# A batch's first four plain score products one batch earlier, in an attention interleave on one core

### What does this kernel compute?

```python
x = x + tanh(g_xattn[0]) * L0_xattn(layernorm(x), ctx, fside)        # softmax(q k^T + bias) v, then wo
x = x + tanh(g_ffn[0])   * L0_ffn(layernorm(x), ...)                 # top 2 of 8 experts, gelu
x = x + tanh(g_xattn[1]) * L1_xattn(layernorm(x), ctx, ctx, mask)    # softmax(q k^T / 4 + mask * -1e9) v
x = x + tanh(g_ffn[1])   * L1_ffn(layernorm(x), ...)                 # top 2 of 8 experts, silu gate, 256 -> 1024 -> 256
```

### What does the change do?

Every batch but the last still gets its 16 plain products. Heads 0 to 3 of batch n + 2 now come in steps 10 and 11 of batch n, two in each, and ahead of the values of batch n + 2 in step 10. Heads 4 to 15 of batch n + 1 come in steps 0 to 5 (before: all 16 in steps 0 to 7, but for the first batch of a layer, which already had 12). The transpose of the maxima comes at the end of step 7, not of step 8. The number of instructions is the same, and the keys of batch n + 2 stay in step 3 of batch n.

```diff
     for b in range(B):
         n = n0 + b
-        heads = [("SN", n + 1, h) for h in range(4 if b == 0 else 0, H)] if b + 1 < B else []
+        heads = [("SN", n + 1, h) for h in range(4, H)] if b + 1 < B else []
+        first = [("SN", n + 2, h) for h in range(4)] if b + 2 < B else []
         for u in range(UNITS):
             order.append(("ST", n, u))
             order += heads[:1]
             if u % 3 == 1 and u >= 4:
                 order += [("PV", n, v) for v in range(u - 4, u - 1)]
             order += heads[1:2]
             heads = heads[2:]
+            if u >= 10:
+                order += first[2 * u - 20:2 * u - 18]
             if b >= 1:
                 order += {2: [("O1", n - 1)], 6: [("O2", n - 1)], 9: [("O3", n - 1)]}.get(u, [])
             if b + 2 < B:
                 transposes, keys, values = context(n + 2)
                 order += {1: transposes, 3: keys, 10: values}.get(u, [])
-            if u == 8 and b + 1 < B:
+            if u == 7 and b + 1 < B:
                 order.append(("MT", n + 1))
         order += [("PV", n, v) for v in range(UNITS - 3, UNITS)] + [("OE", n)]
```

### Where does the old version spend its time?

The page is one execution under the profiler, slowest core; times in us unless marked ns, Lnnn a source line. Parts: engine busy times, 40 slices in busy tenths (PEclk is TensorE's granted clock), DMA queues, the critical chain, the costliest instruction groups (busy, mean ns, idle before and its releaser), DMA issues.

```text
span 794.6 us, 14547 instructions
## 1 busy us (share of the span) xinstructions
PE 615.3 (77%) x4623; PEld 497.6 (63%) x4623; DVE 517.7 (65%) x1356; ACT 397.9 (50%) x704; POOL 133.0 (17%) x138
## 2 busy tenths in 40 slices
PE   1647888888667995768899885245999999999940
PEld 0545777776546884557777763124888888888830
DVE  5457577766278777555777755654877777887622
ACT  1322777778625332134554553224676666677500
POOL 8222103111000000412233200170000000000034
PEclk9966999999657997779999997557999999999975
DMA  5432353331040020643643200058834614431013
GB/s 135 115 94 59 94 136 85 90 87 32 1 121 0 20 57 1 161 147 90 150 106 95 70 3 4 15 171 274 289 116 159 208 55 158 136 121 50 15 40 97
DMA packets 60300, 76.66 MB, mean 96 GB/s; under 512 B 9112, under 2 KB 54532, under 8 KB 60228
## 3 DMA queue, kind: packets, MB, share of 16 engines
q1 hardware_dynamic: 57156, 72.25, 32.2%
q0 software_dynamic: 3072, 3.49, 1.6%
HBM read 80.09 MB, written 7.83 MB: 111 GB/s over the span
## 4 chain that ended last, share of the span: by engine, by line
PE 55%; DVE 13%; issue 9%; ACT 8%; DMA 5%; POOL 5%; SPq 4%; DVEq 0%; ACTq 0%; POOLq 0%
PE bank L626 32%; PE bank L888 4%; SPq L385 4%; PE bank L739 3%; PE bank L752 3%; PE bank L716 3%; ACT pT L990 3%; DVE junk L1220 2%; PE bank L864 2%; POOL x_slots L598 2%; PE bank L873 2%; POOL yk L605 2%; PE bank L668 1%; DMA qm<-nm 1%; PE bank L761 1%
## 5 line engine op out<-in xcount | busy, mean ns | idle before, releaser
L1381 DVE TENSOR_TENSOR e_lo<-e_raw,e_hi 128x1024 fp32r<-128x1024 f32 x100 | 119.1, 1220 | 16.3 <-ACT e_hi L1040 16.2
L1040 ACT ACTIVATE e_hi<-e_raw 128x1024 fp32r<-128x1024 f32 x100 | 103.5, 1053 | 19.9 <-DMA e_raw<-in_L_ffn_W_dram 17.3
L716 PE MATMUL bank<-ks,qm 98*100 98x362 f32 x256 | 90.6, 399 | 8.5 <-DVE mx L1220 2.7
L739 PE MATMUL bank<-qm,ks 98*128 98x200 f32 (+1 forms) x384 | 80.2, 296 | 12.9 <-DMA qm<-nm 8.2
L995 ACT ACTIVATE pT<-bank,maskT 128x400 f32<-128x400 f32 (+1 forms) x96 | 56.0, 593 | 42.7 <-PE bank L739 41.7
L739 PEld LDWEIGHTS bank<-qm,ks 98*128 98x128 f32 (+1 forms) x384 | 63.5, 196 | 20.7 <-issue 13.8
L1220 DVE CUSTOM_DVE_ANT_0 junk<-bank,mrow 100x361 f32<-100x361 f32 x128 | 61.0, 529 | 19.7 <-PE bank L716 17.7
L626 PE MATMUL bank<-e_hi,xst_hi 128*128 128x512 f32 x160 | 67.3, 420 | 3.5 <-DVE e_lo L1381 2.8
L1220 DVE CUSTOM_DVE_ANT_0 junk<-bank,fnat 100x361 f32<-100x361 f32 x128 | 60.6, 529 | 11.3 <-PE bank L716 11.3
L626 PE MATMUL bank<-e_hi,xst_lo 128*128 128x512 f32 x160 | 64.0, 400 | 0.0
L626 PE MATMUL bank<-e_lo,xst_hi 128*128 128x512 f32 x160 | 63.7, 398 | 0.0
(11 more groups left out here) (252 smaller groups left out, 1393.9 us busy)
## 6 DMA issues: line engine op xcount, KB each, us to landing
e_raw<-in_L_ffn_W_dram SPq DMA_DIRECT2D x100, 512.0 KB
ks<-k_hi SPq DMA_DIRECT2D x128, 90.5 KB, 2.2
w<-in_L_ffn_W_dram SPq DMA_DIRECT2D x20, 512.0 KB
ks<-k_lo SPq DMA_DIRECT2D x64, 90.5 KB, 2.2
cnat<-in_ctx_dram SPq DMA_DIRECT2D x16, 256.0 KB, 2.8
qs<-q_hi SPq DMA_DIRECT2D x32, 100.0 KB, 2.2
x_slots<-w_raw SPq DMA_DIRECT2D x1, 2560.0 KB, 9.6
xs<-x_slots SPq DMA_DIRECT2D x20, 128.0 KB, 2.2
```

Source lines behind the costliest of these rows:

```text
L716: pe.matmul(bank[2 + x_ % 3][0:S, 0:NK + 1], qm[n % 3][:, h, :], ks[n % 3][:, h // 2, :], start=True, stop=True).then_inc(sn_ready, 1)
L739: ins = pe.matmul(bank[U % 2][0:KT[t], c:c + 2 * S], ks[n % 3][:, g2, 128 * t:128 * t + KT[t]], qm[n % 3][:, 2 * g2:2 * g2 + 2, :], start= ...
L1040: act.activation(e1[j % 2][0][:, c], e1_raw[:, c], ACT.Copy).then_inc(r_high, 1)
L1381: dve.tensor_tensor(e1[j % 2][1][:, c], e1_raw[:, c], e1[j % 2][0][:, c].bitcast(F32), ALU.subtract)\
```

### How fast was the old version?

| what | value |
|---|---|
| median of 3 runs | 801.72 us |
| profiled execution, its own time | 796.51 us |
| its span in the trace | 794.6 us |
| PE busy (matmul) | 615.3 us, 77% |
| DVE busy | 517.7 us, 65% |
| ACT busy | 397.9 us, 50% |
| mean granted TensorE clock | 0.875 of full speed |
| plain score products (line 716, 256 matmuls) | 90.6 us busy, mean 399 ns |
| transposed scores (line 739, 384 matmuls) | 80.2 us busy, mean 296 ns |

### What was predicted before the run?

The prediction took TensorE's queue to set the pace in the attention stages, then the cycle through the key transfers. Its sum: 801.7 + 57 (waits for keys) + 12 (low clock) - 6 (given back) = 865 us, range 845 to 885.

### What happened to the run time?

Run time went up by 7.8%.

The changed kernel takes 864.78 us (median of 4 runs, 864.48 to 867.32) against 802.36 us (median of 4) before in the same comparison: a ratio of 1.078, with a 95% interval of 1.073 to 1.082. Its profiled execution spans 865.4 us with a mean granted clock of 0.825 (before 794.6 us and 0.875).

What follows compares the result with a forecast made beforehand.

Steps and rivals of the forecast that it cites:

- the slow clock: After each 4 us stall of TensorE the clock falls to 0.50: up to 2 us more work, half taken, 12 us.
- When the keys land: Keys of batch n + 2: product ends at 136.0 us, they land at about 147.7; TensorE waits some 4 us in step 10.
- a batch becomes a ring of keys, transfers, products, values and next keys: Attention stages: after TensorE's wait in step 10, this cycle sets the batch's length, 23.1 us for 18.3.
- The length of the ring: Per batch 11.4 us to the landing, 10.6 of work, 1.1 of moved products: 23.1 for 18.3; 12 x 4.8 = 57 us.
- the work between the early products and the next keys: In each batch's cycle after the keys land: 10.6 us of work as before, and 1.1 us of moved products.
- 6 given back where the rings don't apply: Last batches with plain products, and the wait and low clock layer 1 already had: about 6 us off the total.
- The transpose in step 7: Attention stages: two steps behind the last plain product, the transpose should no longer wait; 0.5 us won a batch.
- The strongest way to the other side: Keys land before step 10, only the transposes' waits count, 12 x 0.8 us: 792 us; faster by over 1%, chance 0.02.

### Why the time is 865 us, and what the prediction had right and wrong

The main cause: the change moves four of a batch's plain score products one batch earlier, and makes TensorE, which works in order, ask in step 10 for keys whose twelve transfers began only after step 3 and have not landed. Twelve times, six batches in each of two layers, it waits, 52.5 us in all, and the slow clock around these waits costs at least 17 us more. With the same order, but with those products reading older keys that had landed, the kernel took 795.67 us, a ratio of 0.987 to the kernel before; with the wait it takes 864.78 us, a ratio of 1.078. With the same four products put behind the values and the last `PV` of the batch, where they ask later, it took 824.97 us, a ratio of 1.025: most of the loss was gone, but the keys still came up to 2.3 us late.

**When the keys land: right, with a slip.** The prediction put 11.4 us between the end of the key product and its use, from SyncE's issues and one earlier wait of TensorE for keys. Its own figures, 136.0 and 147.7, are 11.7 apart; and the kernel before had three such waits, of which that one, 2.13 of 2.6 us, was the largest. Measured in one batch: the product ends at about 154.8 us, the use comes at 166.21, 11.4 us later. The twelve issues take 8.6 us of this, one after the other (7.6 to 9.2 us in the twelve rings), and the last data land 1.55 us behind them. The Trainium skill (DMA: Bandwidth & Descriptors, Issuing engines are not separate DMA queues) says that issuing from several engines saves only the time to start a transfer, "which is usually small relative to the DMA itself". For a single transfer of 90.5 KB the trace agrees, 0.60 of the 2.15 us from the start of its issue to its landing; for twelve in a row the issues are the larger part, since the transfers run beside each other and the issues don't. No run here issued them from two engines.

**That a batch becomes a ring of keys, transfers, products, values and next keys: right.** In such a ring each part waits for the one before, and the next batch's keys are made only when TensorE is past its wait. With the key product moved from step 3 to step 5, which changes nothing but what stands ahead of it, the kernel took 888.09 us, 23 us more, and the waits grew by the same 24 us.

**The length of the ring: too long by 0.65 us.** The prediction said 23.1 us at the full clock, 4.8 more than the 18.3 of a batch. With spare matmuls in the wait, which keep the clock full in eleven of twelve rings and nearly always end before the keys land, it was 22.45 us, 4.15 more (nine such rings have a mean of 22.4). The step that was mis-sized is the work between the early products and the next keys: 11.7 us were forecast, by adding the moved products in full, and 11.0 remained. Over twelve rings this is 8 us too much. The whole kernel says the same: without the slow clock the forecast was 51 us over the kernel before (57 for the rings, less 6 given back where the rings don't apply), and this kernel was 42.6 us over it (847.58 against 805.03). The 6 us were not measured by themselves.

**The slow clock: there, but mis-sized the other way.** The prediction took 12 us, half of what it thought possible. The kernel with spare matmuls in the wait took 847.58 us, 17 us less than without them (21 us by the two ratios), so 1.4 to 1.8 us a ring; its first ring still had the slow clock. In one ring of the changed kernel the clock was 0.50 from 164.0 to 170.8 us and the 18 matmuls of the values took 3.84 us against 2.45 us. The Trainium skill (TensorE: Matmul & The Clock Gate, HAM oscillation) describes a loop whose wait for each tile's data lets the clock fall before every tile; the trace agrees in that the clock was at 0.50 at the end of all twelve waits, of 2.3 to 6.4 us. But in four of them it had fallen 1 to 3 us before the wait began, in the thinly filled steps 6 to 9, which the prediction had run at ScalarE's pace and not at a lower clock.

**The transpose in step 7: right in kind.** Its waits went from 12.0 us to 2.1 us. The prediction counted 0.5 us a batch, 6 us in all; the same order without the wait for keys came out 9 us faster by the medians (805.03 to 795.67). The two profiled executions of that comparison don't show where, since the clock differed between them.

So the total, 865 us forecast and 864.78 measured, is closer than its parts: some 8 us too much in the ring stand against 5 to 9 too little in the clock, and that they cancel so closely is luck. The strongest way to the other side was keys that land in time and a kernel of 792 us; with the wait taken out by other data it took 795.67 us. Only the condition failed.

### What carries over to other kernels?

Before a consumer is moved earlier in an in-order queue, follow its operand back to when it lands, and count the issues of all its transfers: here twelve of 0.6 us and more were 8.6 of the 10 us. No run changed the bytes or the number of transfers, so what larger or fewer ones would give is open. A step that gains 0.8 us at its old wait can turn slack into a ring in which each batch waits for the last one's transfers; a test is to delay the producer and see if the time grows by the same amount. A wait of some microseconds on TensorE also comes with the slow clock, so it is priced above its own length.

### What did the hardware show that was not expected?

In the kernel with the early products behind the values the clock fell to a mean of 0.60 and 0.55 of full in a stretch (156 to 160 us) in which TensorE was 1.96 and 2.00 us of 2 busy. From 154 to 156 us it had been 1.64 of 2 us busy, and from 152 to 156 us no gap of TensorE was longer than about 0.3 us. In the kernel with the changed order and landed keys it dipped likewise, to a mean of 0.91 to 0.93, in batches in which the kernel before had 1.00. Long waits are thus not the only thing that lowers it here; which gaps do was not tried.
